# Loading x ahead of the constants, and spreading the mixing attention with one product

### What is the reference?

```python
def _L0_cond_ref(x, c, weight, c_weight, bias):          # x: (64, 32, 512), 9 taps, 4 groups
    out = lax.conv_general_dilated(x, weight, (1,), [(4, 4)], feature_group_count=4)
    return out + einsum('nd,od->no', c, c_weight)[:, :, None] + bias[None, :, None]

def _L0_cond2_ref(x, embedding, W0, b0, W1, b1, W2, b2, weight, bias_k):
    h = gelu(embedding @ W0 + b0)
    h = gelu(h @ W1 + b1)
    att = softmax(h @ W2 + b2, axis=-1)                  # (64, 8)
    agg_w = einsum('bk,koi->boi', att, weight[..., 0])   # 32 x 32 for each of 64 sequences
    agg_b = att @ bias_k
    return einsum('boi,bih->boh', agg_w, x) + agg_b[:, :, None]

x = x + _L0_attn_ref(_L0_cond_ref(x, cond, ...), ...)    # 32 query heads, 8 kv heads, int4 weights
x = x + _L0_ffn_ref(_L0_cond2_ref(x, cond, ...), ...)
```

### What was edited?

All loads of constants go from SyncE's queue to ScalarE's. SyncE's queue now begins with the tiles 0 to 3 of x. In `spread`, the eight products of a selecting matrix (`sel`, 8 x 1024) with the turned attention become one product of ones (8 x 128) with a matrix of 8 x 512, which VectorE fills ahead of it as the turned attention times a repeated identity. The product with `biask` now runs ahead of it.

```diff
@@ -111,7 +111,7 @@
         su = {}
         for name, rows, n in (("taps", P, FOLDS * 8), ("condT", P, BATCH), ("w0", P, 128), ("w1", P, 128),
                               ("w2", P, MIX), ("cwT", P, 128), ("b0", P, 1), ("b1", P, 1), ("fb", P, 1),
-                              ("b2", BATCH, MIX), ("biask", MIX, 128), ("sel", MIX, MIX * 128),
+                              ("b2", BATCH, MIX), ("biask", MIX, 128), ("sel", MIX, MIX * BATCH),
                               ("mixk", P, MIX * 32), ("h1", P, BATCH), ("h2", P, BATCH), ("att", BATCH, MIX),
                               ("attT", MIX, BATCH), ("attR", P, MIX * TILES), ("prod", P, 512)):
             su[name] = work[0:rows, o:o + n]
@@ -229,22 +229,12 @@
 
         @block.sync
         def _(sp):
-            sp.dma_start(con[:, :], a["con"]).then_inc(con_in, 16)
-            for name in ("taps", "cwT", "condT", "fb"):
-                sp.dma_start(su[name], a[name]).then_inc(con_in, 16)
-
             def load_tile(t, r):
 
                 sp.dma_start(raw[r], a["x_taps"][bass.ds(t, 1), :, :].rearrange("t p n -> p (t n)")).then_inc(x_in[r], 16)
 
-            load_tile(0, 0)
-            load_tile(1, 1)
-            for name in ("w0", "w1", "w2", "b0", "b1", "biask", "sel", "mixk"):
-                sp.dma_start(su[name], a[name]).then_inc(set_in, 16)
-            sp.dma_start(su["b2"], a["b2"].to_broadcast([BATCH, MIX])).then_inc(set_in, 16)
-
-            load_tile(2, 2)
-            load_tile(3, 3)
+            for t in range(RAW):
+                load_tile(t, t)
 
             def load(g, c):
                 sp.dma_start(w32[:, c * 512:(c + 1) * 512].bitcast(I32),
@@ -539,6 +529,13 @@
 
         @block.scalar
         def _(act):
+            act.dma_start(con[:, :], a["con"]).then_inc(con_in, 16)
+            for name in ("taps", "cwT", "condT", "fb"):
+                act.dma_start(su[name], a[name]).then_inc(con_in, 16)
+            for name in ("w0", "w1", "w2", "b0", "b1", "biask", "sel", "mixk"):
+                act.dma_start(su[name], a[name]).then_inc(set_in, 16)
+            act.dma_start(su["b2"], a["b2"].to_broadcast([BATCH, MIX])).then_inc(set_in, 16)
+
             def gelu_1():
                 act.wait_ge(su_pe, 2)
                 nc.scalar.activation(su["h1"], t_bank[:, 64:128], ACT.Gelu, bias=su["b0"]).then_inc(su_act, 1)
@@ -841,6 +838,9 @@
                 nc.vector.tensor_scalar(att, att, st[:, 2, :], None, ALU.mult).then_inc(su_dve, 1)
                 dve.wait_ge(su_pe, 5)
                 nc.vector.tensor_copy(su["attT"], s_bank[0:MIX, 256:320]).then_inc(su_dve, 1)
+                sel = su["sel"].rearrange("p (k b) -> p k b", k=MIX)
+                nc.vector.tensor_tensor(sel, s_bank[0:MIX, 256:320].rearrange("p (k b) -> p k b", k=1)
+                                        .to_broadcast([MIX, MIX, BATCH]), sel, ALU.mult).then_inc(su_dve, 1)
                 dve.wait_ge(su_pe, 6)
                 attR = su["attR"].rearrange("p (k t) -> p k t", k=MIX)
                 for b in range(BPT):
@@ -855,7 +855,7 @@
                 attR = su["attR"].rearrange("p (k t) -> p k t", k=MIX)
                 mixk = su["mixk"].rearrange("p (k o) -> p k o", k=MIX)
                 prod = su["prod"].rearrange("p (t o) -> p t o", t=TILES)
-                dve.wait_ge(su_dve, 7 + 2 * BPT)
+                dve.wait_ge(su_dve, 8 + 2 * BPT)
                 for k in kernels:
                     used(dve, mix_ok, 2 * k - 1)
                     nc.vector.tensor_tensor(mixw[:, :, :] if k == 0 else prod,
@@ -1104,11 +1104,10 @@
 
                 pe.wait_ge(su_dve, 6)
                 nc.tensor.transpose(s_bank[0:MIX, 256:320], su["att"], ident[0:BATCH, 0:BATCH]).then_inc(su_pe, 1)
-                pe.wait_ge(su_dve, 7)
-                for k in range(MIX):
-                    nc.tensor.matmul(t_bank[:, k * 64:(k + 1) * 64], su["sel"][:, k * 128:(k + 1) * 128], su["attT"],
-                                     start=True, stop=True)
-                nc.tensor.matmul(s_bank[:, 320:384], su["biask"], su["attT"], start=True, stop=True).then_inc(su_pe, 1)
+                pe.wait_ge(su_dve, 8)
+                pe.wait_ge(ones_ok, 1)
+                nc.tensor.matmul(s_bank[:, 320:384], su["biask"], su["attT"], start=True, stop=True)
+                nc.tensor.matmul(t_bank[:, :], ones[0:MIX, :], su["sel"], start=True, stop=True).then_inc(su_pe, 1)
 
 
             pe.wait_ge(convw_ok, 1)
@@ -1294,7 +1293,7 @@
             for t in range(2 * RAW, TILES):
                 kt = (t - 2 * RAW) // 2
                 if t == 2 * RAW:
-                    pe.wait_ge(su_dve, 7 + 2 * BPT)
+                    pe.wait_ge(su_dve, 8 + 2 * BPT)
                 else:
                     pe.wait_ge(h_ok, t)
                 convolve(t // RAW, t % RAW)
@@ -1489,10 +1488,8 @@
     con[:, BD32:BD32 + BPT] = (p[:, None] // 32 == np.arange(BPT)[None])
     con[:, ID8:ID8 + 8] = (p[:, None] % 8 == np.arange(8)[None])
     con[:, MK8:MK8 + 8] = (p[:, None] % 64 // 8 == np.arange(8)[None])
-    sel = np.zeros((MIX, MIX, P), np.float32)
-    for k in range(MIX):
-        sel[k, k] = 1.0
-    return con, sel.reshape(MIX, MIX * P)
+    sel = np.repeat(np.eye(MIX, dtype=np.float32), BATCH, axis=1)
+    return con, sel
 
 
 def kernel(**inputs):
```

### What does the profiler show before the change?

One profiled execution on the slowest core, in us unless ns is written; L12 is line 12 of the kernel. 1 busy time (PEld: TensorE's weight loads), 2 busy tenths in 40 slices (PEclk: granted clock), 3 DMA queues, 4 the chain that ended last, 5 costly groups with the idle time before them and its releaser, 6 DMA issues. The chain is left out here.

```text
span 897.7 us, 17938 instructions
## 1 busy us (share of the span) xinstructions
PE 872.2 (97%) x6764; PEld 666.7 (74%) x6764; DVE 660.8 (74%) x1014; ACT 659.8 (73%) x1101; POOL 593.3 (66%) x474
## 2 busy tenths in 40 slices
PE   6999799999999999999999999999999999889998
PEld 2345578888888888888888888888888888657776
DVE  1543688888888888888888888888888888857543
ACT  2367678898889888988898888888888888733331
POOL 0304886888688868877887788778877666643241
PEclk9999999999999999999999999999999999999999
DMA  8874232212121212121212121212111112221112
GB/s 310 356 262 132 75 118 72 83 37 72 24 83 37 72 24 84 36 72 25 86 39 74 27 86 38 68 38 81 51 46 24 26 24 73 99 63 32 48 47 71
DMA packets 30630, 69.92 MB, mean 78 GB/s; under 512 B 5152, under 2 KB 10280, under 8 KB 26960
## 3 DMA queue, kind: packets, MB, share of 16 engines
q1 hardware_dynamic: 30544, 68.77, 24.6%
HBM read 47.26 MB, written 4.19 MB: 57 GB/s over the span
## 5 line engine op out<-in xcount | busy, mean ns | idle before, releaser
L939 DVE SCALAR_TENSOR_TENSOR acc<-bank,wo_scale,acc 128x512 f32<-128x512 f32 x512 | 369.7, 739 | 70.5 <-PE bank L1194 67.6
L582 ACT ACTIVATE bank<-bank,scale 128x512 f32<-128x512 f32 x384 | 237.2, 663 | 41.9 <-PE bank L1151 34.2
L1150 PE MATMUL bank<-hT_hi,w 128*128 128x512 f32 x640 | 259.9, 406 | 3.8 <-ACT bank L598 3.6
L1151 PE MATMUL bank<-hT_lo,w 128*128 128x512 f32 x640 | 250.5, 391 | 0.0
L1193 PE MATMUL bank<-ctx_hi,wo 128*128 128x512 f32 x496 | 195.4, 394 | 3.5 <-DVE acc L939 2.7
L1194 PE MATMUL bank<-ctx_lo,wo 128*128 128x512 f32 x496 | 194.0, 391 | 0.0
L400 POOL TENSOR_TENSOR work<-work,con 128x512 f32<-128x512 f32 x128 | 175.1, 1379 | 9.2 <-DVE work L892 2.1
L1150 PEld LDWEIGHTS bank<-hT_hi,w 128*128 128x128 f32 x640 | 120.3, 188 | 47.7 <-ACT bank L598 12.8
L390 POOL TENSOR_TENSOR work<-work,con 128x512 f32<-128x512 f32 x90 | 116.2, 1291 | 51.1 <-ACT work L591 51.1
L1151 PEld LDWEIGHTS bank<-hT_lo,w 128*128 128x128 f32 x640 | 120.7, 189 | 21.3
L1193 PEld LDWEIGHTS bank<-ctx_hi,wo 128*128 128x128 f32 x496 | 93.1, 188 | 31.9 <-DVE acc L939 9.0
(11 more groups left out here) (141 smaller groups left out, 1255.1 us busy)
## 6 DMA issues: line engine op xcount, KB each, us to landing
acc<-in_x_taps SPq DMA_DIRECT2D x12, 1040.0 KB, 7.3
w<-in_qw SPq DMA_DIRECT2D x48, 256.0 KB, 4.4
work<-plain_k SPq DMA_DIRECT2D x64, 128.0 KB, 2.3
work<-work SPq DMA_DIRECT2D x64, 128.0 KB, 2.3
wo_land<-in_wo SPq DMA_DIRECT2D x8, 1024.0 KB, 5.0
wo_land<-in_x_taps SPq DMA_DIRECT2D x4, 1040.0 KB, 6.9
acc<-in_xT SPq DMA_DIRECT2D x4, 1024.0 KB, 6.6
out_x<-acc SPq DMA_DIRECT2D x7, 512.0 KB, 3.3
```

Source lines behind the costliest of these rows:

```text
L582: nc.scalar.activation(q_bank[h][:, :], q_bank[h][:, :], ACT.Copy, scale=scale_of(n // BLOCKS, C_Q + h, kt)).then_inc(q_scaled, 1)
L939: nc.vector.scalar_tensor_tensor(out=at, in0=(s_bank, v_bank)[k % 2][:, :], scalar=wo_scale[:, bass.ds(g * PARTS + KT * h + k, 1)], in1=at ...
L1150: nc.tensor.matmul(dst[:, :], at, hi, start=kt == 0, stop=False, skip_group_check=kt > 0)
L1151: return nc.tensor.matmul(dst[:, :], at, lo, start=False, stop=True, skip_group_check=kt > 0)
```

### How fast was the old version?

| what | value |
|---|---|
| time of record, median of 3 | 899.92 us (897.96 to 901.49) |
| the profiled execution | 899.51 us, its span 897.7 us |
| TensorE busy (PE) | 872.2 us, 97% of the span |
| VectorE (DVE), ScalarE (ACT), GpSimd (POOL) busy | 660.8, 659.8, 593.3 us |
| convolution of one tile on PE: tile 0, tile 1, tile 7 | 5.34, 2.79, 4.48 us |
| VectorE on 128x512 f32 with a bank of PSUM read (line 807) | 0.69 us |
| `spread`: the transpose of `att` on PE begins | 34.03 us |

### What was expected?

The prediction took TensorE, busy 97% of the span, to bound the kernel. Gains of 1.9 us (start), 0.1 (spread) and 0.9 (granted clock) made 2.9 us off 899.9, or 897.0 us, range 893.0 to 901.0.

### Did it help?

Run time went up by 0.67%.

The kernel became slower. The median is 905.81 us (903.83 to 909.15, 8 runs) against 900.22 us for the kernel before, measured beside it (897.96 to 903.66, 8 runs): a ratio of 1.0067, with a 95% interval of 1.0048 to 1.0086, or 5.6 us.

The account below looks back on a forecast made before the run.

Parts of the forecast that it names:

- TensorE bounds the kernel, so a shift at the start reaches the end: Whole kernel: TensorE is busy 97% of the span, so an earlier or shorter first tile reaches the end almost whole.
- x lands earlier, and the first convolution begins at about 6.3 us for a gain of 1.9 us: Start: x issued at about 0.7 us instead of 3.05, first convolution from about 6.3 us instead of 8.18, gain 1.9 us.
- Its half on x: Start: x, issued at about 0.7 us, shares the DMA engines with the constants, so 1.9 us gained of 2.3.
- Its half on the constants: Start: the constants, slowed by x, should be there by about 6 us; before, VectorE had them at 4.68.
- The strongest way to the other side: Start: x's four tiles crowd out the constants; weights at 12 us, first tile 4 us later, about 904 us; no separate chance.
- The chance of 0.06 for a loss over half a per cent: Whole kernel: chance 0.06 of slower by over 0.5%, beside 0.74 for within 0.5% and 0.2 for faster.
- The spread: From VectorE's copy to tile 7: 2.3 us instead of 2.42 with the new products, gain 0.1 us.
- An even chance that the drop of the granted clock after the spread goes away, worth 0.9 us: Tile 7, behind the spread: even chance of avoiding the clock's fall to 0.50, worth 1.7 us, so counted as 0.9.

### Why was the prediction wrong?

The forecast was 897.0 us, 2.9 us faster than before, in a range of 893.0 to 901.0. The change measured 905.81 us and 5.6 us slower. The main cause: the constants from which the convolution's weights are made landed at 14.83 us instead of 4.68, because, sent from ScalarE's queue, their small rows took turns, one for one, with the 8.3 KB rows of four tiles of x from SyncE's queue in the shared DMA engines; so the first convolution began at 15.47 us instead of 8.18. The new order of loads alone, with the old spread, took 905.39 us against 900.45. With only one tile of x issued beside the constants, the rest of the change kept, they landed at 7.28 us and the kernel took 899.39 us against 899.49. In its profiled execution a wait for the next constants still put tile 1 1.80 us behind the kernel before, and a granted clock that did not fall at tile 7 made up for it.

- **TensorE bounds the kernel, so a shift at the start reaches the end.** Right, and it worked against the forecast: 7.29 us at tile 0 were 6.22 at tile 1, 5.94 at the first scores (near 90 us) and 5.6 in the medians (4.6 in the profiled executions). The 1.07 us between the first two are tile 0 itself, which took 4.27 us instead of 5.34.
- **x lands earlier, and the first convolution begins at about 6.3 us for a gain of 1.9 us.** This is the step that failed. Its half on x was right: tile 0 of x landed at 6.1 us. Its half on the constants was not. It priced the two streams as if each were slowed a little by the other: the constants "should be there by about 6". Of the five loads that the first convolution needs only the first nearly was (6.3 us). The others landed at 8.9, 11.5, 14.3 and 14.8 us, one tile of x apart. The term was a loss of 7.3 us instead of a gain of 1.9. Bytes could not have told it: with four of the five early loads packed into one of 256 KB, cut in one piece a row or in four, the last early constants landed at 9.60 and at 15.09 us.
- The Trainium skill, "DMA: Bandwidth & Descriptors", section "Queues, rings and completion order", says that each DMA engine goes round its queues by packets, and that a packet is typically 9 to 17 descriptors (a descriptor is the order to move one piece). The taking of turns agrees with this trace. The size of a turn does not: what the profile counts as packets are single rows, 8.3 KB each for x, and in three stretches of 0.334 us in a row the two queues moved 16 and 16 of them, one for each of 16 engines, so a turn was one row. By turns of the 8 rows that one engine has of a load (128 rows shared evenly, an estimate), the small rows would come to an engine in bursts with some 2.5 us between them. But the first two of the three stretches are the same slice by slice, and no half microsecond that was read from 3 to 12.5 us has counts that differ by more than three.
- **The strongest way to the other side was that four tiles of x crowd out the constants**, put at 12 us for the constants, 4 us of delay and 904 us. It was right in kind, did not say how the engines share, and was too mild: 14.83 us, and a first convolution 7.29 us later. That 904 lies near the measured 905.81 is in part luck, as tile 0 ran faster and gave 1.07 us back. The chance of 0.06 for a loss over half a per cent was too low: in the kernel before, SyncE's queue carried all the loads, so no row there showed what two queues at work at once do to each other, for better or worse.
- **The spread (the attention weights put on all partitions by one product instead of eight) gives 0.1 us.** The sum was right: from VectorE's copy to tile 7 it took 2.30 us (40.50 to 42.80) instead of 2.42. Its terms partly made up for each other: VectorE's copy and product overlapped and kept TensorE waiting until 41.36, 0.86 us where 0.90 and some handover were allowed; the bias product took 0.27 us of 0.3; the product of 512 columns held TensorE for 1.17 us until tile 7, not 0.9. Alone, with the loads as they were, the new spread measured 900.28 against 899.49 us, ratio 1.0012 (0.9996 to 1.0028): no difference shown.
- **An even chance that the drop of the granted clock after the spread goes away, worth 0.9 us.** Before, tile 7, the convolution behind the spread, took 4.48 us instead of 2.79 at a granted clock down to 0.50. The drop did not go away in the profiled execution of the change: tile 7 took 4.26 us. With the old spread and the new loads it took 4.07, with the new spread and the old loads 4.48. So in both pairs of kernels that differ in the spread alone the drop is there with either spread. With the new spread and a first convolution at 7.92, 10.21 and 10.24 us, tile 7 ran at the full pace, 2.78 to 2.79 us. What decides it stays open.

In the kernel after, tile 7 fell into this stretch of the windows (busy time of TensorE, of its weight loads, VectorE, ScalarE and GpSimd, then the granted clock, 0.53, the DMA share and GB/s):

```profile
43.00:46.00 3.00, 3.00 (x16) 0.59 (x12) 2.84 (x11) 0.00 (x0) 0.04 (x1) 0.53 0.48 200
```

With the early constants in one load, the same tile had the clock at 1.00:

```profile
41.00:43.00 2.00, 2.00 (x22) 0.56 (x15) 1.94 (x6) 0.07 (x1) 0.00 (x0) 1.00 0.35 137
```

Further on the spans differ again. Between the first scores and the next ones' context product TensorE took 13.96 us before (89.19 to 103.15), 15.59 after (95.13 to 110.72) and 16.25 with the spread alone (88.30 to 104.55). Two things go with that in the traces. TensorE waited there once for ScalarE, 3.41, 4.19 and 4.98 us. And the granted clock was low for longer: before, 0.84 from 96 to 100 us and 0.73 from 100 to 104; after, 0.50 from 104 to 108 and 0.66 from 108 to 112; with the spread alone, 0.69 from 96 to 100 and 0.50 from 100 to 104. What sets either was not tried. The kernel with the spread alone stood 0.9 us ahead at the first scores mostly because its tile 0 took 4.73 us instead of 5.34 (0.61), and for the rest because it was 2.39 us from the transpose of the attention weights to tile 7 instead of 2.67 (0.28). By the context product it was 1.40 us behind.

### What carries over to other kernels?

A second queue does not bring small loads past big ones. Here each DMA engine gave the two queues one row in turn, so small rows arrived at the pace of the big rows beside them: count the rows ahead, not the bytes. While four tiles of x stood in the other queue, each load of 128 rows cost one tile, 2.6 to 2.8 us. What is needed first therefore goes ahead of the big transfers in one queue, as in the kernel before (all there at 4.68 us), or in few rows beside few big transfers: with one tile issued and three held back the constants were there at 7.28 us, with four of the loads packed into one at 9.60. Then look at the next group of small loads, which meets the held-back tiles in the same way (3.33 us of wait here), and look for the granted clock before a level time is put down to the new order: in the profiled execution with one tile issued first, tile 7 gave back 1.7 us that the wait had cost.

### What did the runs show of the hardware that was not expected?

- Of two hardware queues with work, each DMA engine took one row from each in turn: 24 and 23 packets in half a microsecond, 0.20 and 0.01 MB. Beside the tiles of x, a load of 12 KB over 128 partitions needed about as long, 2.6 us, as a tile of 1040 KB over 128 partitions.
- Rows cut in four pieces by gaps at the destination took their turns piece by piece: the last early constants landed at 15.09 us, with uncut rows at 9.60.
- ScalarE's queue was as quick as SyncE's when alone (4.80 against 4.68 us). The Trainium skill, "DMA: Bandwidth & Descriptors", section "Issuing engines are not separate DMA queues", says that transfers of all issuing engines run on the same 16 DMA engines and interleave, and that issuing from several saves only the time of issue. These runs agree: the packets of the two queues alternate (24 and 23), and what was saved is issue, x at 0.72 us instead of 3.05. They add that it can cost: the constants landed 10.15 us later.
- The first convolution, the first long work of TensorE, took from 4.01 to 5.35 us in the eight traces, and 2.79 us at full pace. It lasted 5.34 us when it began at 8.18 and 4.27 us when it began at 15.47, but 4.01 us when it began at 7.92, so a later start does not explain it. The windows of the kernel before show a granted clock of 1.00 from 8 to 13 us, although the convolution ran at about half its pace there, so for this first stretch the profile does not show what slowed it.
